# Turning the FFN's normalised rows through VectorE's squares and DRAM, for batches three to eight

### What does this kernel compute?

```python
def _layernorm(x, axis=-1, eps=1e-05):
    m = jnp.mean(x, axis=axis, keepdims=True)
    v = jnp.var(x, axis=axis, keepdims=True)
    return (x - m) / jnp.sqrt(v + eps)

def _L0_ffn_ref(x, W, b, Wq, Wk, A, Bm):
    E, DK, R = (8, 32, 16)
    SCALING = 16.0 / 16.0
    Bt, S, Din = x.shape
    result = jnp.einsum('bsi,oi->bso', x, W) + b
    q = jnp.einsum('bsi,ni->bsn', x, Wq).reshape(Bt, S, E, DK)
    k = jnp.einsum('bsi,ni->bsn', x, Wk).reshape(Bt, S, E, DK)
    scores = jnp.einsum('bsed,bsed->bse', q, k) / math.sqrt(DK)
    w = jax.nn.softmax(scores, axis=-1)
    h = jnp.einsum('bsi,eri->bser', x, A)
    combined = jnp.einsum('bse,bser,eor->bso', w, h, Bm) * SCALING
    return result + combined
...
x = x + _L0_xattn_ref(_layernorm(x, axis=-1), ctx_4096, ...)
x = x + _L0_ffn_ref(_layernorm(x, axis=-1), L0_ffn_W, ...)
```

### What was edited?

For batches `b >= 2` (the third to the eighth) `y_transposes` is gone from TensorE. VectorE transposes the 32x32 squares of `y_sb` into `blocks_t`, the sync queue stores them to `turn_room` in four DMAs and loads them back into `probs_t`, and ScalarE and VectorE make `yt_hi_sb` and `yt_lo_sb` from there instead of from `ps_yt`. VectorE's order changes with it: the statistics of a batch are taken four batches ahead and in the middle of the loop, the normalising and the turn three ahead, and the statistics of batches 2 and 3 and the turn of batch 2 come before the sums of the block before the last. GpSimd's inverse deviations move two batches ahead. The sync queue issues a batch's round trip ahead of the store of an earlier result. The semaphore that let TensorE's first matmuls start is merged with that of the identity's zeros. A declaration of the semaphores `w_done` and `zeros_ready` is cut here.

```diff
...
@@ -316,6 +315,20 @@
 
         def turn_bank(s):
             return ps_o[s % 2] if s < HEAD_TURNS else (ps[0], ps[2])[(s - TAIL_TURNS) % 2]
+
+
+        FIRST_ROOM_Y = 2
+
+        def y_trip(b):
+
+            return TAIL_TURNS - HEAD_TURNS + b - FIRST_ROOM_Y + 1
+
+        def y_load(b):
+
+            return sum(s % 2 == b % 2 for s in range(HEAD_TURNS, TAIL_TURNS)) + (b - FIRST_ROOM_Y) // 2 + 1
+
+        def turned_y(b):
+            return probs_t[:, b % 2, :].rearrange("p (c b q) -> p b c q", c=P // SQUARE, b=C)
 
         block = ctx.enter_context(nc.Block())
 
@@ -456,14 +469,28 @@
             for s in range(4):
                 load_v(s)
 
+            def store_squares(parity):
+                rows = turn_room[parity].rearrange("(k c) (q f) -> c k q f", c=SQUARE, f=P)
+                for q in range(P // SQUARE):
+                    sp.dma_start(rows[:, :, q, :], blocks_t[SQUARE * q:SQUARE * (q + 1), parity, :].rearrange(
+                        "p (k f) -> p k f", f=P)).then_inc(blocks_out, 16)
+
             def store_blocks(s):
-                rows = turn_room[s % 2].rearrange("(k c) (q f) -> c k q f", c=SQUARE, f=P)
                 sp.wait_ge(blocks_turned, s - HEAD_TURNS + 1)
                 if room_turns(s) > 1:
                     sp.wait_ge(probs_turned[s % 2], 16 * (room_turns(s) - 1))
-                for q in range(P // SQUARE):
-                    sp.dma_start(rows[:, :, q, :], blocks_t[SQUARE * q:SQUARE * (q + 1), s % 2, :].rearrange(
-                        "p (k f) -> p k f", f=P)).then_inc(blocks_out, 16)
+                store_squares(s % 2)
+
+            def turn_y(b):
+                sp.wait_ge(blocks_turned, y_trip(b))
+                sp.wait_ge(probs_turned[b % 2], 16 * (y_load(b) - 1))
+                store_squares(b % 2)
+                sp.wait_ge(blocks_out, 64 * y_trip(b))
+
+                sp.wait_ge(pv_done, BLOCKS)
+                if b >= FIRST_ROOM_Y + 2:
+                    sp.wait_ge(yt_lo, b - 1)
+                sp.dma_start(probs_t[:, b % 2, :], turn_room[b % 2]).then_inc(probs_turned[b % 2], 16)
 
             def load_turned(s):
                 sp.wait_ge(blocks_out, 64 * (s - HEAD_TURNS + 1))
@@ -499,7 +526,10 @@
                     load_turned(s - 1)
                 if j == 3 and LAST_EARLY + 3 + g < PAIRS:
                     load_kraw(LAST_EARLY + 3 + g)
+            turn_y(2)
             for b in range(B - 1):
+                if b + 3 < B:
+                    turn_y(b + 3)
                 sp.wait_ge(result_done, b + 1)
                 sp.dma_start(out[b], resid[:, b, :]).then_inc(stored, 16)
 
@@ -531,7 +561,7 @@
                     tt(ksum[:, 3], r[:, 1], ksum[:, 1], ALU.subtract).then_inc(k_summed, 1)
 
             nc.gpsimd.memset(ident[:, :], 0.0).then_inc(ident_zero, 1)
-            pool.wait_ge(ident_zero, 1)
+            pool.wait_ge(ident_zero, 2)
             nc.gpsimd.affine_select(out=ident[:, :], in_=ident[:, :], compare_op=ALU.not_equal, fill=1.0,
                                     base=0, pattern=[[-1, P]], channel_multiplier=1).then_inc(consts_ready, 1)
             nc.gpsimd.memset(minus_half[:, :, :], -0.5).then_inc(consts_ready, 1)
@@ -594,12 +624,14 @@
 
             inverse_deviation(0)
             inverse_deviation(1)
+            inverse_deviation(2)
+            inverse_deviation(3)
             for b in range(B):
                 if b >= 2:
                     pool.wait_ge(result_done, b - 1)
                 tt(resid_b[b % 2], resid[:, b, :], fb_sb, ALU.add).then_inc(resid_b_done, 1)
-                if b + 2 < B:
-                    inverse_deviation(b + 2)
+                if b + 4 < B:
+                    inverse_deviation(b + 4)
 
         @block.scalar
         def _(act):
@@ -804,9 +836,14 @@
             at_high(BLOCKS - 1)
 
             def yt_high(b):
-                act.wait_ge(yt_done, b + 1)
-                copy(yt_hi_sb[:, :, P * (b % 2):P * (b % 2 + 1)],
-                     ps_yt[:, :].rearrange("p (c t) -> p c t", c=C)).then_inc(yt_hi, 1)
+                slot = yt_hi_sb[:, :, P * (b % 2):P * (b % 2 + 1)]
+                if b < FIRST_ROOM_Y:
+                    act.wait_ge(yt_done, b + 1)
+                    copy(slot, ps_yt[:, :].rearrange("p (c t) -> p c t", c=C)).then_inc(yt_hi, 1)
+                else:
+                    act.wait_ge(probs_turned[b % 2], 16 * y_load(b))
+                    act.wait_ge(w_done, b - 1)
+                    copy(slot.rearrange("p b (c q) -> p b c q", c=P // SQUARE), turned_y(b)).then_inc(yt_hi, 1)
 
             yt_high(0)
             act.wait_ge(bm_in, 16)
@@ -977,7 +1014,7 @@
                     dve.wait_ge(v_summed, 4 * m + 2)
                     tt(wide_sum[:, 3], v_raw[:, 1], wide_sum[:, 1], ALU.subtract).then_inc(v_summed, 1)
 
-            nc.vector.memset(part_u3[:, 0:P], 0.0).then_inc(zeros_ready, 1)
+            nc.vector.memset(part_u3[:, 0:P], 0.0).then_inc(ident_zero, 1)
             for i in range(4):
                 plain_low(i)
             second_low(0)
@@ -1133,15 +1170,28 @@
 
             def normalised(b):
                 dve.wait_ge(f_rstd, b + 1)
-                if b >= 2:
+                if b in (2, 3):
                     dve.wait_ge(yt_done, b - 1)
+                elif b >= 4:
+                    dve.wait_ge(blocks_turned, y_trip(b) - 2)
                 nc.vector.tensor_scalar(y_sb[b % 2], resid[:, b, :], mean_var[:, b, 0:1], rstd[:, b:b + 1],
                                         ALU.subtract, ALU.mult).then_inc(y_done, 1)
+
+            def turn_y(b):
+                dve.wait_ge(y_done, b + 1)
+                dve.wait_ge(blocks_out, 64 * (y_trip(b) - (1 if b < FIRST_ROOM_Y + 2 else 2)))
+                nc.vector.transpose(blocks_t[:, b % 2, :].rearrange("p (k b q) -> p k b q", k=P // SQUARE, b=C),
+                                    y_sb[b % 2].rearrange("p (b k c) -> p k b c", b=C, c=SQUARE)).then_inc(blocks_turned, 1)
 
             def yt_low(b):
                 ts = slice(P * (b % 2), P * (b % 2 + 1))
                 dve.wait_ge(yt_hi, b + 1)
-                sub(yt_lo_sb[:, :, ts], ps_yt[:, :].rearrange("p (c t) -> p c t", c=C), yt_hi_sb[:, :, ts]).then_inc(yt_lo, 1)
+                if b < FIRST_ROOM_Y:
+                    sub(yt_lo_sb[:, :, ts], ps_yt[:, :].rearrange("p (c t) -> p c t", c=C),
+                        yt_hi_sb[:, :, ts]).then_inc(yt_lo, 1)
+                else:
+                    squares = [t[:, :, ts].rearrange("p b (c q) -> p b c q", c=P // SQUARE) for t in (yt_lo_sb, yt_hi_sb)]
+                    sub(squares[0], turned_y(b), squares[1]).then_inc(yt_lo, 1)
 
             def result(b, part=0, columns=slice(0, D)):
                 dve.wait_ge(fo_done, b + 1)
@@ -1165,7 +1215,12 @@
             add_output(BLOCKS - 3, (1,))
             normalised(1)
             yt_low(0)
+            dve.wait_ge(o_added, 2 * (BLOCKS - 2))
+            normalise(2)
             sub(fka_lo[:, :, 0:E * DK], fk_raw, fka_hi[:, :, 0:E * DK]).then_inc(fka_lo_done, 1)
+            normalised(2)
+            turn_y(2)
+            normalise(3)
             add_output(BLOCKS - 2)
             dve.wait_ge(o_added, 2 * (BLOCKS - 1))
 
@@ -1176,11 +1231,9 @@
             for b in range(B):
                 if b + 1 < B:
                     yt_low(b + 1)
-                if b == 2:
-                    dve.wait_ge(o_added, 2 * BLOCKS)
-                if b + 2 < B:
-                    normalise(b + 2)
-                    normalised(b + 2)
+                if b + 3 < B:
+                    normalised(b + 3)
+                    turn_y(b + 3)
                 q = b % 2
                 if b == 0:
                     dve.wait_ge(bm_hi_done, 1)
@@ -1197,6 +1250,10 @@
                 dve.wait_ge(route_sum, b + 1)
                 nc.vector.tensor_reduce(router_nm[:, q:q + 1], router[:, q, :], AX_X, ALU.max,
                                         negate=True).then_inc(route_max, 1)
+                if b == 1:
+                    dve.wait_ge(o_added, 2 * BLOCKS)
+                if b + 4 < B:
+                    normalise(b + 4)
                 if b == B - 1:
                     u_low(b - 1)
                 dve.wait_ge(route_exp, b + 1)
@@ -1321,7 +1378,7 @@
                 m.then_inc(scores_done, 1)
 
 
-            pe.wait_ge(zeros_ready, 1)
+            pe.wait_ge(ident_zero, 2)
             for i in range(WARM):
                 pe.matmul(ps[7][:, 0:P], part_u3[:, 0:P], part_u3[:, 0:P], start=True, stop=True)
             for k in range(2):
@@ -1502,13 +1559,12 @@
                     yh, yl = yt(b)[c]
                     pe.matmul(ps_w[b % 2][:, :], yh, fw_hi[:, c, :], start=(c == 0), stop=False)
                     pe.matmul(ps_w[b % 2][:, :], yh, fw_lo[:, c, :], start=False, stop=False)
-                    pe.matmul(ps_w[b % 2][:, :], yl, fw_hi[:, c, :], start=False, stop=False)
+                    m = pe.matmul(ps_w[b % 2][:, :], yl, fw_hi[:, c, :], start=False, stop=False)
```

(6 more changed lines are left out.)

### Where does the old version spend its time?

The page is one execution under the profiler, slowest core; times in us unless marked ns, Lnnn a source line. Parts: engine busy times, 40 slices in busy tenths (PEclk is TensorE's granted clock), DMA queues, the critical chain, the costliest instruction groups (busy, mean ns, idle before and its releaser), DMA issues.

```text
span 828.1 us, 12660 instructions
## 1 busy us (share of the span) xinstructions
PE 822.5 (99%) x4222; PEld 700.9 (85%) x4222; DVE 586.8 (71%) x976; ACT 386.6 (47%) x957; POOL 261.6 (32%) x239
## 2 busy tenths in 40 slices
PE   9999999999999999999999999999999999999998
PEld 8888888888888888888888888888888888888897
DVE  6865835945757787777677767776777777788663
ACT  5643633532552465844444444454445444473221
POOL 0000000000000002955555555555555555362121
PEclk9999999999999999999999999999999999999999
DMA  8546537749976447476666666656665655750011
GB/s 310 187 158 201 177 144 216 210 147 184 228 260 193 145 166 248 130 221 186 208 204 182 187 207 205 186 182 207 205 187 182 206 180 162 258 163 1 14 39 51
DMA packets 122144, 147.53 MB, mean 178 GB/s; under 512 B 12640, under 2 KB 77024, under 8 KB 121824
## 3 DMA queue, kind: packets, MB, share of 16 engines
q1 hardware_dynamic: 122080, 146.72, 57.6%
HBM read 96.34 MB, written 50.34 MB: 177 GB/s over the span
## 4 chain that ended last, share of the span: by engine, by line
PE 99%; issue 0%; DVEq 0%; ACT 0%; DVE 0%
PE ps L1267 18%; PE ps L1268 18%; PE ps L1269 18%; PE ps L1409 7%; PE ps L1411 7%; PE ps L1410 7%; PE ps L1375 7%; PE ps L1320 7%; PE ps L1460 1%; PE ps L1458 1%; PE ps L1459 1%; PE ps L1505 1%; PE ps L1504 1%; PE ps L1503 1%; PE ps L1278 1%; PE ps L1277 1%
## 5 line engine op out<-in xcount | busy, mean ns | idle before, releaser
L607 ACT ACTIVATE part<-ps 128x512 f32<-128x512 f32 x138 | 82.5, 598 | 294.7 <-PE ps L1269 294.7
L515 POOL TENSOR_TENSOR probs<-probs,row_scale 128x512 f32<-128x512 f32 x64 | 67.5, 1055 | 183.0 <-DVE row_scale L1123 182.8
L515 POOL TENSOR_TENSOR bias_mask<-room,mask_neg 128x512 f32<-128x512 f32 x64 | 74.3, 1162 | 123.0 <-DMA room<-bias 123.0
L1409 PE MATMUL ps<-wo_hi,at_hi 128*128 128x512 f32 x256 | 102.5, 400 | 0.0
L758 ACT ACTIVATE probs<-probs,neg_max 128x128 f32<-128x128 f32 x256 | 99.2, 391 | 3.3 <-DVE neg_max L1106 3.2
L1411 PE MATMUL ps<-wo_hi,at_lo 128*128 128x512 f32 x256 | 100.2, 391 | 0.0
L1410 PE MATMUL ps<-wo_lo,at_hi 128*128 128x512 f32 x256 | 99.6, 389 | 0.0
L1065 DVE TENSOR_TENSOR resid<-ps,resid 128x512 f32<-128x512 f32 x128 | 85.1, 685 | 19.5 <-PE ps L1411 19.4
L1267 PE MATMUL ps<-wide_hi,kw_hi 128*128 128x512 f32 x224 | 96.5, 431 | 0.0
L1269 PE MATMUL ps<-wide_hi,kw_lo 128*128 128x512 f32 x224 | 87.9, 392 | 0.0
L1268 PE MATMUL ps<-wide_lo,kw_hi 128*128 128x512 f32 x224 | 87.5, 391 | 0.0
(11 more groups left out here) (134 smaller groups left out, 1697.8 us busy)
## 6 DMA issues: line engine op xcount, KB each, us to landing
k_room<-stage SPq DMA_DIRECT2D x64, 256.0 KB, 2.1
v_room<-stage SPq DMA_DIRECT2D x64, 256.0 KB, 2.6
room<-k_room SPq DMA_DIRECT2D x64, 256.0 KB, 2.8
room<-v_room SPq DMA_DIRECT2D x64, 256.0 KB, 3.5
kraw<-wqk SPq DMA_DIRECT2D x30, 512.0 KB, 4.9
turn_room<-blocks_t SPq DMA_DIRECT2D x224, 64.0 KB, 1.8
probs_t<-turn_room SPq DMA_DIRECT2D x56, 256.0 KB, 4.0
room<-wv SPq DMA_DIRECT2D x16, 512.0 KB, 6.2
```

Source lines behind the costliest of these rows:

```text
L515: return nc.gpsimd.tensor_tensor(o, a, b, op)
L607: return nc.scalar.activation(o, i, ACT.Copy)
L1409: pe.matmul(ps_o[i][:, :], ah, wh, start=(h == 0), stop=False)
```

### What were the times without the change?

| What | Number |
|---|---|
| device time, median of 3 | 828.86 us (828.51 to 828.98) |
| profiled execution: its own time, its span | 829.91 us, 828.1 us |
| TensorE matmul busy in the span | 822.5 us (99%) |
| VectorE, ScalarE, GpSimd busy in the span | 586.8, 386.6, 261.6 us |
| the chain that ended last, TensorE's share | 99% |
| busy in 785 to 790 us: PE, DVE, ACT, POOL | 5.00, 3.02, 0.99, 1.85 us |
| busy in 795 to 800 us: PE, DVE, ACT, POOL | 5.00, 3.38, 0.96, 1.60 us |
| busy in 815 to 820 us: PE, DVE, ACT, POOL | 5.00, 1.74, 1.16, 1.28 us |
| granted clock of TensorE, 740 to 829 us | 1.00 |
| VectorE's transpose of squares in the attention, 128x512 | 701 ns in the mean |

### Did it help?

New time over old: 0.9971, so close to no change.

The kernel after takes 826.87 us (median of 9 runs, 825.74 to 828.16); the kernel before, run beside it, took 829.14 us (828.51 to 830.58). The ratio is 0.9971, with a 95% interval of 0.9962 to 0.9980: 2.3 us less. The profiled execution took 827.87 us with a span of 826.0 us.

What follows compares the result with a forecast made beforehand. TensorE, busy throughout the FFN, was taken to set the end; six groups at 0.44 us give 2.6 us, with the added work hidden. Forecast 826.4 us, range 825.7 to 828.0; chance of faster by over 0.2% 0.80.

Steps and rivals of the forecast that it cites:

- The price of a group: FFN: one batch's four PE transposes take 0.44 us of TensorE; taking six such sets away gives 2.6 us.
- the round trip is hidden: FFN: the way through DRAM, some 10 us, is covered by turning three batches ahead, over 20 us.
- the 4.0 us of the attention: FFN, y's way through DRAM: the load was put at about 4.0 us, beside about 1.8 us for stores.
- The tight place: FFN's start: VectorE's added work delays fka_lo's subtraction about 1 us, the sums some 3.5 us; TensorE still needs both later.
- TensorE would wait there once for 2 to 3 us: FFN's start: VectorE's longer queue or y(3)'s wait for y(2)'s stores delays the router's first results; gain gone, 828.9 us.
- The new order of statistics and normalising: Rival in the experiments, FFN: working further ahead took waits off TensorE or closed its gaps; alone, about 826.9 us; no chance given.

### Why was the prediction right, and where a term of it missed?

The main cause: TensorE was busy without a break through the FFN, and the change took 24 transposes of 128x128 off it, six groups of four, at 0.11 us each. From the first transpose of y to the last of u, TensorE's stretch fell from 65.04 to 62.44 us, by 2.60 us. With identity transposes of the same number put back in the same places, and all else left as in the changed kernel, it was 65.03 us again, and the kernel took 829.4 us, as the old kernel beside it did; the changed kernel had taken 826.9 us. With the transposes taken out of the old kernel and nothing in their place it was 62.43 us, and the kernel took 827.1 us.

- The price of a group, 0.44 us from the starts of its neighbours, was right: six groups were forecast at 2.6 us, and the stretch lost 2.60 us. The duration column would have misled: one transpose lasts 0.27 us in its row and a group 0.60 us, but they overlap with what stands around them. Eight transposes instead of four raised the stretch by another 2.69 us over six groups, so the price goes with the number of transposes. The Trainium skill (TensorE: Matmul & The Clock Gate, Part 4: PE-mode transpose) gives about 275 ns for a 128x128 transpose within a kernel, in a sentence on bf16. The rows here, of f32 transposes, agree as a duration (271 to 273 ns in the mean), and in a stream one took 0.11 us of TensorE.
- The time forecast, 826.4 us, was 2.5 us under the first three runs of the old kernel. Measured were 826.87 us beside 829.14 us, a gain of 2.3 us. The missing 0.3 us does not lie in the FFN, where the stretch lost all of the 2.60 us. It is within the noise: the interval of the ratio allows a gain of 1.7 to 3.2 us, and the changed kernel's runs go from 825.74 to 828.16 us. A good part of that spread arises before the FFN: among six profiled kernels that do the same work there, the FFN began between 757.21 and 759.09 us. It began latest in the two in which TensorE's waits before it add up to most (2.8 and 3.1 us, 1.5 to 2.2 us in the others).
- That the round trip is hidden was right; its terms were not all right. Forecast was some 10 us from VectorE's turn to the low part; the fifth batch's y took 12.9 us. The load took 2.6 us here and not the 4.0 us of the attention, but the stores waited 5 us in the sync queue, behind the store of an earlier batch's result, which waited for that result. The forecast had no term for that. TensorE used the data 5.6 us after they were ready, so the three batches of lead covered it.
- The tight place was named rightly: the queue of work on VectorE at the FFN's start. It was feared that TensorE would wait there once for 2 to 3 us. Counted from the FFN's start, the subtraction of `fka_lo` ended 1.0 us later than in the old kernel, and the sums of the attention's block before the last 3.7 us later; forecast were about 1 and 3.5 us. The subtraction of `fka_lo` was done 0.99 us before the matmul that waits for it began, and those sums at least 1.93 us before theirs. The wait did not come: TensorE's only wait in the FFN is 0.4 us for the last batch's u, the router-weighted product that the adapters take, as before.
- The new order of statistics and normalising, made alone in the old kernel, left the time at 829.2 us (ratio 0.9997, 0.9984 to 1.0009) and the stretch at 65.02 us. It is there to give the round trip its lead, not a gain of its own.

The Trainium skill (VectorE: DVE Perf Modes, Rules for kernel authors) advises TensorE for a 128x128 transpose if its result may go to PSUM. By that rule the old form would be the better one. Here the measurement decides the other way: 0.44 us of the engine that sets the end were worth more than a way of 12.9 us over engines and queues that had time.

### What carries over to other kernels?

Where one engine is busy without a break, as TensorE was here, look for work that can be taken off it: here 2.60 us of it came back whole, as the detour had enough lead. Price such work by the distance between the starts of its neighbours, not by its rows' durations. Look through the order of the queue that carries the detour: an entry that waits for a result holds up everything behind it, 5 us here, and the lead has to cover that too.

### What was unexpected of the hardware?

VectorE's normalising of one batch, an operation with one tensor input, took 0.54 us in some batches and 1.51 us in others:

```profile
774.01 0.54 DVE L1177 TENSOR_SCALAR stage<-resid,mean_var,inv_root 128x512 f32<-128x512 f32 x1
...
780.29 1.51 DVE L1177 TENSOR_SCALAR stage<-resid,mean_var,inv_root 128x512 f32<-128x512 f32 x1
```

The slow ones lie beside GpSimd's sum of the residual and the bias, here from GpSimd's timeline:

```profile
779.85 1.66 POOL L545 TENSOR_TENSOR stage<-resid,room 128x512 f32<-128x512 f32 x1 [0.51 <-DVE resid L1199]
```

The fast one has no GpSimd work beside it. In the kernel before, one normalising at 765.56 us, likewise beside such a sum, took 1.51 us too. The change put the normalising of three batches onto such a sum, where the kernel before had one; with VectorE off the path that cost nothing. With the new order made alone in the kernel before, the normalising began late in the sum and lost less, as VectorE's and GpSimd's timelines of that kernel show:

```profile
779.49 0.68 DVE L1140 TENSOR_SCALAR stage<-resid,mean_var,inv_root 128x512 f32<-128x512 f32 x1
778.58 1.30 POOL L515 TENSOR_TENSOR stage<-resid,room 128x512 f32<-128x512 f32 x1 [0.52 <-DVE resid L1151]
```

In all seven such cases of these three kernels the normalising ended 0.28 to 0.29 us after the sum, however early it had begun (here at 779.49 + 0.68 = 780.17 against 779.88), as if it had waited for the sum. The ones that began in the last 0.06 us of a sum took 0.54 us. It goes the other way too: in the kernel after, GpSimd's sums that began during VectorE's subtraction from `probs_t` took 1.66 to 1.77 us, the others 1.28 to 1.30 us. The Trainium skill (GPSIMD Engine Reference, Specifications) says that GpSimd shares its SBUF interfaces with VectorE and that some of VectorE's instructions contend for them. That would fit, but no run here kept the two apart on purpose, so this cause is argued and not shown.
